# A power of eight unread numbers on GpSimd ahead of each pair of indirect transfers

**Trace summary.** How to read it: one execution, slowest core, us unless ns; L and a number is a source line. 1 busy time by engine, 2 the same in 40 slices (tenths; PEclk the granted TensorE clock), 3 DMA queues, 4 the chain that set the end, 5 groups by cost and what they waited for, 6 DMA issues and landing times.

```text
span 659.1 us, 15540 instructions
## 1 busy us (share of the span) xinstructions
PE 571.6 (87%) x5117; PEld 429.0 (65%) x5166; DVE 409.5 (62%) x1135; ACT 401.5 (61%) x723; POOL 328.4 (50%) x441
## 2 busy tenths in 40 slices
PE   2688999989699999999899999999999999877650
PEld 2465566646375656656567897898987678867640
DVE  6698788596586988798975434534674326243322
ACT  4356665656478476567667598889466977333420
POOL 6834643795285487375475033101333767542534
PEclk9799999999899999999999999999999999998985
DMA  6160625035751210010171778676787357888952
GB/s 177 33 238 18 223 92 172 25 81 159 183 175 49 84 30 1 17 33 19 26 246 43 231 244 279 196 239 209 230 264 256 106 179 231 265 268 281 290 175 60
DMA packets 64734, 100.99 MB, mean 153 GB/s; under 512 B 9276, under 2 KB 50016, under 8 KB 64224
## 3 DMA queue, kind: packets, MB, share of 16 engines
q1 hardware_dynamic: 60560, 91.60, 44.7%
q0 software_dynamic: 4096, 8.40, 4.2%
HBM read 83.89 MB, written 32.79 MB: 177 GB/s over the span
## 4 chain that ended last, share of the span: by engine, by line
PE 57%; DVE 20%; issue 10%; ACT 6%; DMA 3%; POOL 3%; SPq 1%; POOLq 0%; DVEq 0%; ACTq 0%
DVE negmax L1001 11%; PE banks L1386 10%; PE banks L1394 9%; PE banks L1307 9%; PE banks L1289 6%; PE banks L1228 5%; PE banks L1277 5%; PE banks L1369 4%; PE banks L1364 3%; ACT probs L867 3%; PE banks L1279 2%; ACT hblk L905 2%; DMA got<-ys,from_row 2%; DVE stats L952 1%; POOL xn L697 1%
## 5 line engine op out<-in xcount | busy, mean ns | idle before, releaser
L1001 DVE TENSOR_REDUCE negmax<-banks 128x2 f32<-128x768 f32 (+3 forms) x192 | 193.1, 1039 | 44.0 <-PE banks L1279 43.2
L867 ACT ACTIVATE probs<-banks 128x1024 f32<-128x1024 f32 (+2 forms) x192 | 157.0, 895 | 34.3 <-PE banks L1289 33.8
L743 POOL TENSOR_SCALAR_AFFINE_SELECT probs<-probs 128x512 f32<-128x512 f32 x128 | 79.6, 635 | 129.9 <-ACT probs L867 129.1
L905 ACT ACTIVATE hblk<-banks,wcur 128x128 f32<-128x128 f32 x340 | 95.3, 374 | 80.1 <-PE banks L1386 79.6
L1277 PE MATMUL banks<-kpad,qst 128*128 128x384 bf16 (+3 forms) x486 | 110.7, 300 | 11.1 <-issue 5.9
L767 POOL DMA_INDIRECT xs<-x2n,row x64 | 63.0, 984 | 96.7 <-DVE row L1085 81.9
L1386 PE MATMUL banks<-xblkT,wcur 128*128 128x128 f32 x680 | 93.4, 281 | 17.1 <-issue 9.0
L1386 PEld LDWEIGHTS banks<-xblkT,wcur 128*128 128x128 f32 x680 | 83.3, 193 | 25.9 <-issue 13.5
L1279 PE MATMUL banks<-future,identb 128*128 128x128 bf16 x512 | 96.7, 222 | 2.6 <-DVE negmax L1001 0.9
L1394 PE MATMUL banks<-wcur,hblk 128*128 128x128 f32 x680 | 91.8, 280 | 3.3 <-ACT hblk L905 2.8
L1289 PE MATMUL banks<-qmst,kpad 128*128 128x256 bf16 (+3 forms) x489 | 87.3, 298 | 7.1 <-DVE negmax L1001 2.6
(11 more groups left out here) (142 smaller groups left out, 757.7 us busy)
## 6 DMA issues: line engine op xcount, KB each, us to landing
wcur<-wtab SPq DMA_DIRECT2D x85, 578.0 KB, 5.2
xs<-in_L_attn_x SPq DMA_DIRECT2D x8, 1188.0 KB, 6.7
xblk<-xs SPq DMA_DIRECT2D x85, 64.0 KB
ys<-yblk SPq DMA_DIRECT2D x41, 128.0 KB, 3.7
kpad<-kst SPq DMA_DIRECT2D x64, 64.0 KB, 2.1
xs<-in_L_attn_x SPq DMA_DIRECT2D x8, 505.0 KB, 4.1
acc<-in_L_attn_x SPq DMA_DIRECT2D x8, 256.0 KB, 5.1
wtab<-in_L_ffn_Wproj SPq DMA_DIRECT2D x4, 512.0 KB
```

Source lines behind the costliest of these rows:

```text
L743: pool.affine_select(out=v, in_=v, compare_op=ALU.is_ge, fill=0.0, base=0, pattern=[[0, R], [1, P]], channel_multiplier=-1).then_inc(maske ...
L867: nc.scalar.activation(probs[:, g % 2, heads[0]:heads[-1] + 1, PCOL[tiles]:PCOL[tiles] + P * tiles], unit_view(PLACE["E", b, n], tiles), A ...
L905: ins = nc.scalar.activation(hblk[:, k % 3, q, :], one(PLACE["HB", g, s])[:, P * q:P * q + P], ACT.Gelu_apprx_tanh, bias=wcur[:, k % NW, 2 ...
L1001: dve.tensor_reduce(negmax[:, g, tiles - 1, heads[0]:heads[-1] + 1], unit_view(PLACE["M", b, n], tiles), AX.X, ALU.max, negate=True).then_ ...
```

**Timings so far.**

- time, median of 3 runs: 662.07 us (661.27 to 662.13)
- the profiled execution's own time: 660.86 us
- its span: 659.1 us
- TensorE matmuls busy: 571.6 us (87%)
- VectorE busy: 409.5 us (62%)
- ScalarE busy: 401.5 us (61%)
- GpSimd busy: 328.4 us (50%)
- chain that ended last, by engine: PE 57%, DVE 20%, issue 10%, ACT 6%, DMA 3%, POOL 3%

**Reference program.**

```python
x = x + attn(layernorm(x), wq, wk, wv, wo, head_dirs, scale)     # causal, q and k of 3 numbers a head
h = layernorm(x)
shared = gelu(h @ Wfc_s + bfc_s) @ Wproj_s + bproj_s
p = softmax(h @ Wr); topk_p, topk_i = top_k(p, 2); topk_p /= sum(topk_p)
routed = sum over e of (gelu(h @ Wfc[e] + bfc[e]) @ Wproj[e] + bproj[e]) * gate[:, e]
x = x + shared + routed
```

**Modification.** A new tile `idle` of eight numbers on each partition is written by GpSimd as a power of `half` (all -0.5), ahead of each `SC` step of batches 5 to 7 (12 times) and each `GA` step (32 times), and waited for. Nothing reads `idle`. All orders stay.

```diff
+        idle = sb("idle", [P, 2 * NT])
...
+            def pause():
+
+                link(pool.tensor_tensor(idle[:], half[:].unsqueeze(1).to_broadcast([P, 2, NT]),
+                                        half[:].unsqueeze(1).to_broadcast([P, 2, NT]), ALU.pow))
+
             def send_rows(b, i):
 
                 g = GROUP_OF[b]
+                if b >= 5:
+                    pause()
                 pool.wait_ge(rows_ready, nth("RC", b))
...
             def get_rows(b, i):
 
                 g = GROUP_OF[b]
+                pause()
                 pairs = pairs_up_to(g + 1, 0)
```

**Effect.** The edit cost 3.9% of the run time.

| | before | after |
|---|---|---|
| time, median | 661.21 us (10 runs) | 687.02 us (10 runs) |
| ratio after to before | | 1.0386, 95% interval 1.0357 to 1.0416 |
| span of the profiled execution | 659.1 us | 685.8 us |
| GpSimd busy | 328.4 us | 404.6 us |
| TensorE matmuls busy | 571.6 us | 575.7 us |

The ratio is worth 25.5 us (23.6 to 27.5). GpSimd is busy 76 us more; a third of that reached the end.

The account below looks back on a forecast made before the run. GpSimd's fixed order of indirect transfers, on which VectorE and through it TensorE wait, was taken to bound the kernel, the last fetches setting the end. 662.1 + 12 (first stretch) + 11 (tail) = 685 us, range 672 to 693.

Parts of the forecast that it names:

- the first stretch: 504.9 us to the fetch at 556.7: eleven pauses, 20.4 us, less about 8 idle; VectorE and TensorE about 12 us later.
- The price of a pause: Each added, waited-for power of eight numbers on GpSimd: estimated 1.85 us, with bounds 1.05 and 2.1.
- The masks and the earlier fetches: Masks of batch 7, written by GpSimd between fetches: late by less than the about 12 us of VectorE and TensorE.
- The middle: Fetch at 556.7 to 613.9 us: GpSimd's delay, about 20 us, just hidden; it had over 25 us of idle time.
- The tail: 613.9 to 652.0 us: eleven more pauses, 20.4 us, less 9.4 us of idle time that vanishes; 11 us slower.
- The side named as the strongest for no loss: Power costs no more for eight numbers, every pause runs in waiting time; stays at 662 us; within 0.2% given 0.02.

**Why the prediction was right, with the first stretch sized too low.**

The forecast was 685 us, in a range of 672 to 693; measured were 687.02 us, 25.5 us over the kernel before where 23 were reckoned. The paths and the order of size came out; that the sum came within 3 us is in part luck, as two errors in size partly cancelled. With a pause at the 1.75 us that it really cost, the same working would have given some 2 us less, 683, and the first stretch was reckoned over 4 us too short.

**The main cause.** GpSimd works in a fixed order, and of the 44 added powers 22 stand in two stretches where others wait for that order. In the first the fetches of batches 0 to 2 and the masks of batch 7 share GpSimd with them; the rows of the fetches come late to VectorE's sums (it waited 41.7 us for such rows, against 21.5 before), and TensorE waits behind VectorE: 16.3 us by the two traces, +13.8 us (11.1 to 16.6) with the powers of those fetches alone. In the second the last 24 transfers set the end themselves: 10.0 us by the two traces, +6.7 us (4.2 to 9.2) with the powers of the fetches of batches 5 to 7 alone. The other twenty powers, ahead of the sends and of the fetches of batches 3 and 4, cost 2.1 us alone (0.1 to 4.0). The three parts add to 22.6 us, which their intervals don't tell from 25.5.

**The price of a pause.** Estimated at 1.85 us, for the power and for the whole pause; measured 1.67 us for the power and 1.75 us for the pause. Right in kind, the pause 6% high. The issue of a transfer holds GpSimd as well: one takes 0.94 us or more, and the next power starts only as it ends (the transfer at 550.99 us took 0.95 us, and the power behind it, which no semaphore holds back, started at 551.96). The Trainium skill (GPSIMD Engine Reference, 4. When to use GPSIMD) says that the descriptors of a DMA issued through GpSimd are generated by cores of GpSimd itself. The trace agrees with that, by these 0.94 us.

**The first stretch: 12 us forecast, 16.3 measured.** This is the step that was mis-sized. The prediction took the eleven pauses between the first fetch of batch 0 and the last of batch 2, subtracted all idle time of GpSimd on the way, 8 us, and took the rest as what VectorE and TensorE lose. The pauses alone are 19.25 us, and the last fetch of batch 2 was 13.1 us later against the first one, so 6.1 us were absorbed. The other 3.2 us came behind it, and the prediction had no term for them. The rows landed 6.51 us after their issue, against 5.12 before. This may be chance: with the powers of batches 0 to 2 alone it was 4.47. TensorE then took 2.07 us for eight matmuls that took 1.16 before, and 1.42 for the next eight that took 0.89. Its granted clock was 0.82 of 2.4 GHz on average from 570.1 to 579.4 us and 0.87 from 579.4 to 593.4, a mixture of 1.2 and 2.4 GHz, after an idle time of 5.93 us; in the like stretches before it was 1.00, after an idle time of 1.67 us. The Trainium skill (TensorE: Matmul & The Clock Gate, Part 1) says that the slow clock is the state at rest and that activity lifts it. By that rule the longer wait costs a second time; the trace agrees, with some 1.4 us. With the powers of batches 0 to 2 alone it happened too: an idle time of 4.73 us, then 2.08 us for the same eight matmuls. In the changed kernel there was an earlier case: behind the idle time of 6.43 us, the wait for the rows of batch 0, the clock was 0.50, which is 1.2 GHz, from 533.6 to 538.0 us.

**The masks and the earlier fetches.** The prediction said that the masks of batch 7, which GpSimd writes between the fetches, would be late by less than the 12 us, and left them and the fetches of batches 0 and 1 out of the sum. The masks were late by less, 8.4 us, but that part of the list was no side matter. With powers ahead of only the seven fetches that stand before the last masks, the kernel was 7.7 us slower (5.0 to 10.5), where the pauses less all idle time on the way, the way the prediction counted, give 2.5. These pauses make the rows of batches 0 and 1 late for VectorE's sums, and TensorE waits behind VectorE: 6.43 us in the changed kernel, for rows of batch 0, and 3.13 us with those seven powers alone, for rows of batch 1. The last masks were written 2.1 and 1.5 us before TensorE came to them, so in these traces they were not what it waited for last; no run tells how much they would have cost by themselves. Through TensorE the second norm of batch 7 comes late, and with the seven powers alone GpSimd waited for that norm as long as before, 3.44 us against 3.67. For pauses ahead of the last masks that idle time is no reserve. For pauses behind them it is: in the changed kernel three more stand between the last mask and the norm, 5.25 us, and 3.5 us of them fitted into it.

**The middle.** The prediction said that between the last fetch of batch 2 and the first of batch 5 GpSimd's own delay stays just hidden. In the changed kernel it did. Thirteen pauses fall there, 22.75 us (24 at the prediction's price, where it said about 20), and 19.5 us of them fitted into idle time. The first fetch of batch 5 still had to wait 3.68 us for VectorE, and the way to it from the loads of the last group's rows (602.73 us) was as long as before, 27.8 against 27.6 us. With powers ahead of only the sends and the fetches of batches 3 and 4, where the others are not late themselves, the delay did reach VectorE's ordered list, which waited 3.85 us for rows of batch 3 where it had waited for none before; the cost was the 2.1 us named above.

**The tail: 11 us forecast, 10.0 measured.** Right. The prediction took the eleven pauses behind the first fetch of batch 5 less the idle time among them: eleven pauses are 19.25 us, and 9.2 us of idle time vanished, where 9.4 had been counted. That the absorbed part is fixed was shown with powers of four numbers: the tail then grew by 3.1 us, not by 6.4.

**The side named as the strongest for no loss** was a power that costs no more for eight numbers and lies in idle time. Neither holds: it cost 0.62 us more, and the work behind 22 of the 44 was waited for.

**What to carry to other kernels.**

Work added to an engine that is only half busy costs what it adds in the stretches where its order is waited for, less part of the idle time there, and nearly nothing elsewhere: 20 powers cost 2 us, 24 others some 20. Before idle time is subtracted, look at what ends it. If it ends by an engine that waits, through others, for this engine's own earlier work, it moves along when that earlier work comes late, and takes in only what is added behind it. And a wait can lie ahead of the one that the chain of the kernel before shows: the wait for the rows of batch 0 was not in the chain of the kernel before, and the powers made TensorE stand still there for 6.43 us.

**What the runs showed of the hardware.**

GpSimd's power took 1.046 us for four numbers on each partition and 1.671 us for eight. If it grows evenly, that is 0.156 us for each further number on each partition and 0.42 us that stays, an estimate from these two sizes.

The first indirect transfer behind a power mostly took 1.02 us and started 0.28 us after the power's end; the next took 0.95 us.

An idle time of TensorE of 5.93 us was followed by matmuls at a mean of 0.26 us (eight in 2.07 us), where one of 1.67 us was followed by a mean of 0.15 us. Behind one of 6.43 us the granted clock was 0.50 for over 4 us.
